# One of four input scalings of a state-space layer moved from ScalarE to GpSimd

### What is the reference?

```python
def _L1_attn_ref(x, A_log, D_skip, W_x, W_dt, b_dt):
    xp = jnp.einsum('bld,de->ble', x, W_x)
    ...
    dt = jax.nn.softplus(jnp.einsum('blr,rd->bld', dt_low, W_dt) + b_dt)
    A = -jnp.exp(A_log)

    def step(h, inp):
        dt_t, Bp_t, C_t, x_t = inp
        dA = jnp.exp(dt_t[..., None] * A)
        h = dA * h + (dt_t * x_t)[..., None] * Bp_t[:, None, :]
        y = jnp.einsum('bdn,bn->bd', h, C_t)
        return (h, y)
    ...
    return y + x * D_skip

def _L1_ffn_ref(x, w_gate, w_up, w_down):
    h = jax.nn.silu(jnp.einsum('bsh,hi->bsi', x, w_gate)) * jnp.einsum('bsh,hi->bsi', x, w_up)
    h_sparse = _sparsify_2to4(h)
    return jnp.einsum('bsi,ih->bsh', h_sparse, w_down)
```

### What does the change do?

The first of the four scalings of each unit leaves ScalarE's program, and GpSimd's loop makes all four; TensorE waits for GpSimd's semaphore alone.

```diff
@@ gpsimd, scale_inputs(p)
-                        for m in range(1, TB):
+                        for m in range(TB):
                             j = b * TB + m
                             pool.tensor_scalar(xbt[:, p % RB, m, :], xdt[:, j, :], crow[:, j, n:n + 1], 1.0,
                                                ALU.mult, ALU.mult).then_inc(xbt_pool, 1)
@@ tensor, feed(p, k)
                         if k == 0:
-                            pe.wait_ge(xbt_act, p + 1)
-                            pe.wait_ge(xbt_pool, 3 * p + 3)
+                            pe.wait_ge(xbt_pool, 4 * p + 4)
@@ scalar
-                    def scale_inputs(p):
-
-                        n, b = UNITS[p]
-                        act.wait_ge(s_xdt, 2 * b + 2)
-                        act.wait_ge(c_ready, b + 1)
-                        if p >= RB:
-                            act.wait_ge(d_ps, 2 * (p - RB) + 2)
-                        j = b * TB
-                        act.activation(xbt[:, p % RB, 0, :], xdt[:, j, :], ACT.Copy,
-                                       scale=crow[:, j, n:n + 1]).then_inc(xbt_act, 1)
...
-                    scale_inputs(0)
                     decay(0)
-                    scale_inputs(1)
                     decay(1)
...
-                        if p + 2 < NU:
-                            scale_inputs(p + 2)
                         if p > 0:
                             scale_state(p - 1)
```

More of the change, by code:

```diff
@@ L1660, in two_layers @@
             da_ready = sem("z_da")
-            xbt_act = sem("z_xbt_act")
             xbt_pool = sem("z_xbt_pool")
```

### Where does the old version spend its time?

The page is one execution under the profiler, slowest core; times in us unless marked ns, Lnnn a source line. Parts: engine busy times, 40 slices in busy tenths (PEclk is TensorE's granted clock), DMA queues, the critical chain, the costliest instruction groups (busy, mean ns, idle before and its releaser), DMA issues. The chain is left out here.

```text
span 751.0 us, 13596 instructions
## 1 busy us (share of the span) xinstructions
PE 680.5 (91%) x3862; PEld 558.6 (74%) x3863; DVE 592.1 (79%) x1417; ACT 428.7 (57%) x963; POOL 319.2 (43%) x495
## 2 busy tenths in 40 slices
PE   3899999799999996999999989999898787999986
PEld 2788888456666654888888878888786676788875
DVE  6389898755555556888888889888696988999996
ACT  2376666422222223666566665666656768979793
POOL 6111165300100115477655654542215645667665
PEclk9999999899999999999999999999999998999999
DMA  7344265011111103222111111110100000000000
GB/s 253 102 142 157 99 215 197 15 35 43 50 49 42 43 22 98 74 84 74 52 56 42 43 52 34 50 36 29 29 2 0 1 1 0 1 2 15 15 2 29
DMA packets 34981, 42.94 MB, mean 57 GB/s; under 512 B 4720, under 2 KB 31152, under 8 KB 33904
## 3 DMA queue, kind: packets, MB, share of 16 engines
q1 hardware_dynamic: 32336, 35.21, 14.7%
q0 software_dynamic: 2592, 7.08, 2.8%
HBM read 33.10 MB, written 9.18 MB: 56 GB/s over the span
## 5 line engine op out<-in xcount | busy, mean ns | idle before, releaser
L1452 ACT ACTIVATE sc<-sc,nmax 128x128 f32<-128x128 f32 (+3 forms) x128 | 71.4, 559 | 57.9 <-DVE nmax L1519 57.8
L807 PE MATMUL ps<-ew,xT 128*128 x184 | 84.6, 603 | 0.8 <-ACT xT L840 0.5
L2017 DVE TENSOR_TENSOR_SCAN hs<-da,ps 128x512 f32<-128x512 f32 x64 | 74.3, 1200 | 0.6 <-PE ps L1806 0.6
L1378 PE MATMUL ps<-ident,sc 128*128 128x128 f32 x320 | 58.1, 280 | 10.6 <-DVE sc L1528 9.9
L1528 DVE TENSOR_SCALAR sc<-sc,rrec 128x128 f32<-128x128 f32 (+3 forms) x128 | 63.7, 498 | 4.5
L771 POOL DMA_DIRECT2D y_scratch<-e_y x22 | 12.0, 546 | 123.7 <-DVE e_y L870 123.7
L1533 DVE TENSOR_TENSOR pT_l<-ps,pT_h 128x128 fp32r<-128x128 f32 (+3 forms) x128 | 61.7, 484 | 3.3 <-ACT pT_h L1445 0.9
L1445 ACT ACTIVATE pT_h<-ps 128x128 fp32r<-128x128 f32 (+3 forms) x128 | 55.1, 430 | 16.1 <-PE ps L1378 13.4
L589 DVE SCALAR_TENSOR_TENSOR index<-irelu,small,index 128x128 f32<-128x128 f32 (+3 forms) x128 | 63.4, 552 | 0.8
L1519 DVE CUSTOM_DVE_ANT_0 sc<-ps,index 128x128 f32<-128x128 f32 (+3 forms) x128 | 60.8, 483 | 3.4 <-PE ps L59 1.1
L64 POOL TENSOR_SCALAR wq_h<-wq_raw 128x256 fp32r<-128x256 f32 x48 | 19.9, 415 | 102.4 <-PE ps L59 64.8
(11 more groups left out here) (240 smaller groups left out, 2179.7 us busy)
## 6 DMA issues: line engine op xcount, KB each, us to landing
ew<-in_L_experts SPq DMA_DIRECT2D x8, 1536.0 KB
wq_raw<-in_L_attn_wq SPq DMA_DIRECT2D x32, 128.0 KB, 2.2
wo_raw<-in_L_attn_wo SPq DMA_DIRECT2D x32, 128.0 KB, 2.2
slots_scratch<-zero_row SPq DMA_DIRECT2D x1, 2944.0 KB, 10.9
xg<-slots_scratch SPq DMA_DIRECT2D x23, 128.0 KB, 2.0
y_scratch<-e_y POOLq DMA_DIRECT2D x22, 128.0 KB, 2.0
wq_raw<-in_L_attn_wq_idx SPq DMA_DIRECT2D x16, 128.0 KB, 2.4
xg<-in_L_mlp SPq DMA_DIRECT2D x8, 256.0 KB, 2.6
```

What stands on the lines that cost most here:

```text
L807: last = pe.matmul(ps[:, bank, :], xT[:, u, k, :], ewf[:, bass.ds(e * WE + (at + k * HE), HE)], start=k == 0, stop=k == KD - 1)
L1378: last = pe.transpose(ps[:, PT0 + j % 2, n * P:(n + 1) * P], pr[:, u, j, n * P:(n + 1) * P], ident[:, :])
L1452: act.activation(pr[:, u, j, 0:width(j)], sc[:, u, j, 0:width(j)], ACT.Exp, bias=nmax[:, u, j:j + 1], scale=-1.0, accum_out=rowsum[:, u, j ...
L2017: dve.tensor_tensor_scan(hs[:, p % RH, k, :], da[:, p % RD, k, :], ps[:, DB + k, :], 0.0, ALU.mult, ALU.add).then_inc(s_scan, 1)
```

### How long did it take before?

| | us |
|---|---|
| median of 3 runs | 752.55 (750.49 to 757.7) |
| the profiled execution's own time | 752.66 |
| its span | 751.0 |

### Did it help?

Run time went up by 0.62%.

The changed kernel takes 756.86 us (median of 5 runs, 756.2 to 759.9) where the kernel before took 752.55 (by now also 5 runs, 750.49 to 757.7): a ratio of 1.0062, with a 95% interval from 1.0033 to 1.0092. It is a little slower, inside the predicted range.

A forecast was written before the change was run, and what follows sets the result against it. The prediction took VectorE to set the last part's pace: 752.5 - 1.5 (ScalarE relieved) + 2.8 (addition) + 1.0 (short comparisons) + 0.5 (first unit) = 755.3, so 755 us; range 749.5 to 760 us.

The forecast's parts named there:

- GpSimd's addition runs into VectorE's first comparison: Last part: GpSimd's own-tile addition, behind two scalings, runs some 0.7 us into the comparison in four of eight rounds, 2.8 us lost.
- The fourth scaling meets short comparisons: Last part, GpSimd beside VectorE: short comparisons that meet the fourth scaling cost 1 us.
- The first unit waits for four scalings in a row: First unit of the last part: it now waits for four scalings in a row on GpSimd, 0.5 us lost.
- ScalarE's 1.5 us back: Last part, where VectorE waits: a few waits behind one ScalarE scaling, some 0.4 us each, go; 1.5 us gained.

### Why was the prediction right in its outcome, and which terms were off?

The prediction was 755 us, 2.8 us above the kernel before and within 1% of it. Measured: 756.86 us, 4.3 us above, ratio 1.0062. In the traces the last part, from the start of VectorE's statistics for the second normalisation to the start of its last addition, grew by 4.40 us.

- **The main cause.** GpSimd's 32 added scalings, 15.5 us, push its work into VectorE's normalisation and into VectorE instructions that take both operands from SBUF, and VectorE is the engine that sets the pace. Its busy time in the last part rose from 164.14 to 169.14 us with the same instructions. With the fourth scaling on GpSimd and ScalarE keeping its own (into a spare tile) VectorE was busy for 2.85 us longer and the last part grew by 4.19 us, the rest of it at a wait behind matmuls at half TensorE's clock. The other 2.15 us of the changed kernel's busy time came with ScalarE's relief, as told below, though by itself that is a gain: with ScalarE relieved and GpSimd left at three scalings (one tile unscaled) it shrank by 2.81 us. The Trainium skill states such a contention in "SBUF — State Buffer", section "Who interferes with whom": a VectorE instruction with two SBUF inputs contends with a GpSimd instruction that reads SBUF. The trace agrees: comparisons of 0.68 us took up to 1.77 us beside a GpSimd addition or product, and the scan, with one operand in PSUM, took 1200 and 1198 ns.
- **GpSimd's addition runs into VectorE's first comparison: right, somewhat too large.** The forecast was 2.8 us, four rounds at 0.7 us. Six rounds became longer, by 0.07 to 0.55 us, 1.9 us in sum.
- **The fourth scaling meets short comparisons: right in size.** The forecast was 1 us. In the rounds, nine instructions grew by 0.13 to 0.20 us, 1.4 us in sum, and one that no longer met a scaling shrank by 0.23.
- **The first unit waits for four scalings in a row, 0.5 us: wrong place.** The first scan did start 0.40 us late in its stretch, but VectorE had been waiting for ScalarE behind it, and the delay was gone behind the two scans. The two extra scalings cost something else there: GpSimd's three skip instructions (two products with D_skip and a sum) came later against VectorE's normalisation, which went from 2.73 to 3.65 us, 0.92 us.
- **ScalarE's 1.5 us back: the step that failed.** The prediction took nearly all that ScalarE loses to be off the path, and what it gives back to be a gain of its own. Alone the relief is even larger, 2.81 us in the trace. But beside the fourth scaling it was worth nothing: with ScalarE kept busy the last part took 181.37 us, with ScalarE relieved 181.58. Between these two kernels VectorE's idle time did fall, by 1.94 us (0.36 of it at a wait behind TensorE's lower clock, below), but its busy time rose by 2.15. ScalarE's earlier result released GpSimd's addition and the skip instructions behind it 1.62 us earlier against the start of the last part (585.24 less 582.79, less the 0.83 by which that part began sooner), into three comparisons of the first round that took 1.76 us each instead of 0.68: 3.24 us. With ScalarE kept busy the addition came where it had been, and the three comparisons took 0.68 us. Of the 3.24 us, 1.86 came back, as a short comparison and the masking, which had met the last skip instruction and the next addition before, took 0.29 and 1.71 us instead of 1.06 and 2.80.
- **Not foreseen: TensorE's clock.** In one round TensorE waited 2.03 us for VectorE's scan, which came behind a comparison that had grown by 0.55 us; in the kernel before it waited 0.63 us there. After this pause TensorE had the lower of its two clocks for about 3 us, the next matmuls came late, and VectorE waited 1.32 us for ScalarE's result of them, 0.27 in the kernel before: some 1.05 us of the time. In the changed kernel (stretch, length, TensorE's matmul and weight busy us, VectorE, ScalarE, GpSimd, clock, DMA, GB/s, and the wait):

```profile
712.00:715.00 3.00, 0.97 (x6) 0.53 (x5) 3.00 (x5) 2.97 (x5) 1.33 (x1) 1.00 0.00 0
715.00:718.00 3.00, 2.88 (x15) 2.48 (x14) 2.97 (x6) 2.98 (x6) 2.90 (x5) 0.50 0.02 5
724.30 0.69 DVE L2024 TENSOR_TENSOR f_hid<-sil,ps 128x512 f32<-128x512 f32 x1 [1.32 <-ACT sil L1913]
```

and in the kernel before, in the same round:

```profile
712.00:715.00 3.00, 1.98 (x17) 1.69 (x17) 3.00 (x6) 2.97 (x5) 3.00 (x4) 1.00 0.00 0
715.00:717.00 2.00, 2.00 (x19) 2.00 (x18) 1.93 (x7) 2.00 (x4) 0.33 (x1) 1.00 0.04 8
```

In 715 to 718 us the clock is 0.50, 1.2 GHz; the kernel before kept 1.00, 2.4 GHz. That this pause brought the lower clock is not shown. One round earlier the changed kernel had a pause of 2.01 us, up to 694.90 us, and kept the full clock; the kernel before had one of 1.43 us there and had the clock at 0.50 from 694.9 to 698.2 us.

That the time came out so near the forecast is in part luck: the first round's 1.4 us (3.24 less 1.86) and the 1.05 us behind the lower clock were in no term, and the term of the addition was 0.9 us too large.

Was it the addition in particular? With GpSimd's addition put ahead of the scalings in the step in which VectorE compares, the first comparison fell from 1139 to 860 ns, and the three behind it rose from about 813 to 867, 939 and 863 ns; the last part took 181.46 us. So the loss goes with GpSimd's work beside the comparisons, whichever it is. That the loss comes from TensorE getting its inputs late is ruled out by the same kernel, whose inputs are later still, and by the changed kernel's scans, which waited 0.8 us in all for TensorE, 0.6 before. What stays open is how much a better order of GpSimd's work would win: with the skip blocks moved VectorE's busy time fell to 165.86 us, but TensorE ran at half its clock in other places, its last matmuls among them, and the last part was only 0.66 us shorter.

### What carries over to other kernels?

When VectorE sets the pace, GpSimd's spare time is not free: look which VectorE instructions read two operands from SBUF, and count what moved GpSimd work does beside them, not its share of the span. A gain and a loss of one change need not add up: in the traces relieving ScalarE was worth 2.8 us alone and nothing beside the fourth scaling, because a faster engine also starts its followers earlier. In a kernel whose other parts scatter by some microseconds, measure the changed stretch from the trace between two fixed instructions, and keep in mind that one trace is one execution.

### What did the runs show of the hardware?

Where a VectorE comparison and a GpSimd product stand side by side the rows read as if they took turns. In the first round of the changed kernel the comparisons took 1.77, 1.76 and 1.75 us and GpSimd's instructions beside them 1.58, 1.73 and 1.71, where each alone took 0.68 and 1.28. Each of these comparisons ended some 0.55 us after one of GpSimd's instructions (584.92 after 584.37, 586.60 after 586.05, 588.28 after 587.73). Both wait, VectorE for 1.1 us each time, most of a GpSimd instruction. Beside scalings of 0.46 us a comparison lost only about 0.2 us (0.88 to 0.92 us, with the addition put ahead of the scalings).

An instruction with one tensor operand can be held up too: VectorE's normalisation, f32 in SBUF on both sides, took 970 ns beside GpSimd's skip instructions, 740 ns where it met fewer of them, and 574 ns where it met mostly scalings (means of four). In the first two cases only the first of the four was long, 2.43 and 1.51 us, and it ended 0.14 us after the last of GpSimd's three skip instructions. The same section of the Trainium skill ("SBUF — State Buffer", "Who interferes with whom") names such an operation, `tensor_scalar`, among those that can take the pair of ports shared with GpSimd in a 2-port mode; no run here shows the mode itself.
